# Reordered loads, waits and halo projections in the first phase of an eight-core pre-norm attention and feed-forward layer

**Profiler page.** How to read it: one execution, slowest core, us unless ns; L and a number is a source line. 1 busy time by engine, 2 the same in 40 slices (tenths; PEclk the granted TensorE clock), 3 DMA queues, 4 the chain that set the end, 5 groups by cost and what they waited for, 6 DMA issues and landing times.

```text
span 2769.8 us, 104471 instructions; the slowest of 8 cores (2754.7 to 2769.8 us)
## 1 busy us (share of the span) xinstructions
PE 2442.1 (88%) x48107; PEld 1427.1 (52%) x48107; DVE 799.5 (29%) x1257; ACT 2243.4 (81%) x2698; POOL 105.2 (4%) x112
## 2 busy tenths in 40 slices
PE   3999686999899989999999999889898988877998
PEld 1445443556565555565555555555555554443443
DVE  3656564112122211222112111111111110116665
ACT  3333465899899989999999999999999999984453
POOL 1000001000000000000000000000000020002100
PEclk9999899999999999999999999999999999998999
DMA  9310585231322142132034122212312262010101
GB/s 209 114 62 17 163 286 192 107 124 41 86 95 85 32 132 79 48 103 82 29 109 147 50 78 105 84 53 94 116 49 71 98 127 41 3 48 15 61 39 54
DMA packets 69624, 244.37 MB, mean 88 GB/s; under 512 B 21828, under 2 KB 28100, under 8 KB 52808
## 3 DMA queue, kind: packets, MB, share of 16 engines
q1 hardware_dynamic: 32936, 185.26, 18.9%
q0 software_dynamic: 36256, 52.43, 8.5%
HBM read 214.61 MB, written 41.94 MB: 93 GB/s over the span
## 4 chain that ended last, share of the span: by engine, by line
ACT 47%; PE 42%; DVE 5%; issue 3%; DMA 2%; SPq 0%; POOL 0%; DVEq 0%; ACTq 0%; POOLq 0%
ACT Pr L1128 46%; PE PS L878 7%; PE PS L857 7%; PE PS L913 7%; PE PS L701 4%; PE PS L685 4%; PE PS L887 3%; PE PS L995 2%; PE PS L986 2%; DVE bst L330 2%; PE PS L976 2%; PE PS L951 2%; DVE vst L357 1%; DMA wkq<-w_qk 1%; DMA hm<-hmask 1%
## 5 line engine op out<-in xcount | busy, mean ns | idle before, releaser
L1128 ACT ACTIVATE Pr<-PS 128x912 bf16<-128x912 f32 x2304 | 1921.6, 971 | 97.6 <-PE PS L857 97.2
L857 PE MATMUL PS<-qT,kT 64*128 64x228 bf16 x9216 | 714.3, 262 | 131.8 <-ACT Pr L1128 124.6
L878 PE MATMUL PS<-Pr,Vp 128*32 128x228 bf16 x18432 | 752.7, 264 | 34.9 <-DMA Vp<-v_d 14.0
L887 PE MATMUL PS<-Pr,f 128*32 128x228 bf16 x9216 | 623.5, 259 | 4.9 <-issue 4.9
L857 PEld LDWEIGHTS PS<-qT,kT 64*128 64x128 bf16 x9216 | 322.6, 94 | 586.4 <-ACT Pr L1128 506.9
L878 PEld LDWEIGHTS PS<-Pr,Vp 128*32 128x32 bf16 x18432 | 403.7, 95 | 187.8 <-issue 155.0
L913 PE MATMUL PS<-xTg,wkq 128*32 128x512 bf16 (+1 forms) x4704 | 310.2, 370 | 18.7 <-DMA wkq<-w_qk 11.7
L484 DVE TENSOR_SCALAR kT<-PS,bqk_s 128x512 bf16<-128x512 f32 x112 | 84.1, 751 | 702.2 <-PE PS L913 702.2
L887 PEld LDWEIGHTS PS<-Pr,f 128*32 128x32 bf16 x9216 | 252.2, 98 | 9.8 <-issue 9.5
L685 PE MATMUL PS<-wvB,xTg 128*128 128x512 bf16 x648 | 159.2, 394 | 25.2 <-ACT xTg L1059 25.2
L504 DVE RECIPROCAL vd<-PS 128x228 f32<-128x228 f32 x72 | 114.0, 1583 | 197.1 <-PE PS L922 197.1
(11 more groups left out here) (146 smaller groups left out, 1619.5 us busy)
## 6 DMA issues: line engine op xcount, KB each, us to landing
xTg<-xT_d SPq DMA_DIRECT2D x112, 1024.0 KB, 4.9
Vp<-x_k SPq DMA_DIRECT2D x12, 2048.0 KB, 13.6
xT_d<-xTg SPq DMA_DIRECT2D x16, 1024.0 KB, 5.7
v_d<-vst POOLq DMA_DIRECT2D x32, 512.0 KB, 4.9
Vp<-v_d POOLq DMA_DIRECT2D x32, 512.0 KB, 7.7
kT<-x_k SPq DMA_DIRECT2D x4, 2048.0 KB, 10.1
E<-x_k SPq DMA_DIRECT2D x3, 2048.0 KB, 12.1
y<-Vp SPq DMA_DIRECT2D x12, 512.0 KB, 2.7
```

The costliest lines, as they stand in the source:

```text
L857: m = e.matmul(PS[:, o:o + CW], kT[64 * h:64 * h + 64, k0:k0 + 128], qT[64 * h:64 * h + 64, qs:qs + CW], start=True, stop=True, tile_posit ...
L878: m = e.matmul(PS[32 * q:32 * q + 32, 3072:3072 + CW], Vp[:, v0 + 32 * q:v0 + 32 * q + 32], Pr[:, a:a + CW], start=(t == 0 and kb == 0), s ...
L887: m = e.matmul(PS[32 * q:32 * q + 32, 3072 + CW:3072 + 2 * CW], f16[:, kb:kb + 1].broadcast_to((128, 32)), Pr[:, a:a + CW], start=False, s ...
L1128: a = e.activation(out=Pr[:, 912 * (i % 6):912 * (i % 6) + 912].rearrange("p (h m) -> p h m", h=2), in_=bank(2 * (i % 3), 2).rearrange("p ...
```

**Timings so far.**

- time, median of 3 runs: 2774.5 us (2770.39 to 2947.0)
- the profiled execution's own time: 2772.34 us
- span of the slowest core: 2769.8 us (cores 2754.7 to 2769.8)
- TensorE busy: 2442.1 us, 88%
- ScalarE busy: 2243.4 us, 81%
- VectorE busy: 799.5 us, 29%
- exponentials of the scores, ScalarE: 2304 of 971 ns, 1921.6 us
- chain that ended last: ScalarE 47%, TensorE 42%, VectorE 5%, DMA 2%
- mean granted TensorE clock: 0.981 to 0.984

**Computes.**

```python
# x = x + attn(layernorm(x)); x = x + ffn(layernorm(x))
v = x @ w_v + b_v
wq, wk = split(x @ w_wqk + b_wqk)                      # per window of 64 tokens
wattn = softmax(wq @ wk.T * SCALE + w_bias)            # w_bias depends on the key alone
wout = wattn @ v_window
q, k = split(x @ w_qk + b_qk)
attn = softmax(q @ k.T + g_bias)                       # all 8192 keys, g_bias depends on the key alone
out = (wout + attn @ v) @ w_out + b_out
# ffn, with x_prev the token before
xr = mu_r * x + (1 - mu_r) * x_prev;  xk = mu_k * x + (1 - mu_k) * x_prev
y = sigmoid(xr @ W_r.T) * (square(relu(xk @ W_k.T)) @ W_v.T)
```

**Change tried.**

- The ten small tables are issued by ScalarE's queue at its start, not by SyncE behind the first x. VectorE takes the statistics of group 0 before it waits for them. The four blocks of the first x have a semaphore each, and each block's statistics wait for that block.
- GpSimd issues the first half of w_v, and then waits for all of the first x before it issues the other weights.
- TensorE's value projections wait for `xTg` per block of 128 tokens, not per group.
- In the own groups, projection 12 goes ahead of the first windowed scores, and the last windowed transpose of a group is done after the first value projection of the next.
- The 16 halo projections (64 columns) go before group 4's value projections, and the x loads into `E` and `kT` wait only for them.
- In groups 6 to 15 the square root of the group after is issued behind the last `xTg` copy, not ahead of it.
- The first pair's V is loaded in quarters with a semaphore each; three quarters are issued after the store of group 13, the last one when all stores have landed. The values of a pair wait for their quarter.

```diff
-SU = [26 * g for g in range(5)] + [127 + 5 * i for i in range(12)]
+SU = [0, 26, 52, 78, 120] + [127 + 5 * i for i in range(12)]
...
         def sync_program(e):
             for j in range(4):
                 e.dma_start(out=x_blk(0, j), in_=g_["x_k"][128 * j:128 * (j + 1), :]
-                            ).then_inc(s_x[0], 16)
-            for dst, nm in ((gbs, "gb"), (idb, "ident"), (sel, "sel"), (bqk, "bqk"), (bwqk, "bwqk"),
-                            (bv2, "bv"), (mur, "mur"), (muk, "muk"), (wb1, "wbv"), (hm, "hmask")):
-                e.dma_start(out=dst[:, :], in_=g_[nm]).then_inc(s_cst, 16)
+                            ).then_inc(s_x0[j], 16)
...
                     else:
-                        e.wait_ge(s_um, SU[4] + 20)
+                        e.wait_ge(s_um, SU[4])
...
         def vector_sweep(e):
+            for j in range(4):
+                vector_stats(e, 0, j)
             e.wait_ge(s_cst, 16 * 10)
...
-            for j in range(4):
-                vector_stats(e, 0, j)
             e.wait_ge(s_gmt, 1)
...
             for g in range(NOWN):
                 u0 = SU[g]
-                e.wait_ge(s_xe, 4 * (g + 1))
                 for j in range(4):
+                    e.wait_ge(s_xe, 4 * g + j + 1)
                     tensor_v(e, u0 + j, g, j, 0)
+                    if j == 0 and g > 0:
+                        tensor_tl(e, g - 1, 7)
...
                 for s in range(10):
+                    if g == 0 and s == 0:
+                        e.wait_ge(s_ww1, 32)
+                    if s == 0:
+                        tensor_lp(e, u0 + 12, g, wwq, 4, 0, 512)
                     if s < 8:
                         tensor_ls(e, g, s)
...
+            e.wait_ge(s_xe, 20)
+            for i in range(16):
+                tensor_lp(e, SU[3] + 26 + i, NOWN, wwq if i < 8 else wwk, i % 8, 448, 64)
+            tensor_tl(e, 3, 7)
             g, u0 = NOWN, SU[NOWN]
-            e.wait_ge(s_xe, 4 * (g + 1))
             for j in range(4):
+                e.wait_ge(s_xe, 4 * g + j + 1)
                 tensor_v(e, u0 + j, g, j, 0)
                 tensor_transposes(e, g + 1, j)
-            for i in range(16):
-                tensor_lp(e, u0 + 4 + i, g, wwq if i < 8 else wwk, i % 8, 448, 64)
...
             for g in range(NOWN + 1, NG):
                 u0 = SU[g]
-                e.wait_ge(s_xe, 4 * (g + 1))
                 for j in range(4):
+                    e.wait_ge(s_xe, 4 * g + j + 1)
                     tensor_v(e, u0 + j, g, j, 0)
...
         def tensor_values(e, n):
...
-            if k == 0 and c == 0:
-                e.wait_ge(s_vp[p % 2], 64 * (p // 2 + 1))
...
             for t in ts:
                 i = TPP * p + TPC * c + t
+                if c == 0 and t % 8 == 0:
+                    e.wait_ge(s_vp[p % 2][t // 8], 16 * (p // 2 + 1))
...
         def scalar_sweep(e):
+            for dst, nm in ((idb, "ident"), (gbs, "gb"), (sel, "sel"), (bqk, "bqk"), (bwqk, "bwqk"),
+                            (bv2, "bv"), (mur, "mur"), (muk, "muk"), (wb1, "wbv"), (hm, "hmask")):
+                e.dma_start(out=dst[:, :], in_=g_[nm]).then_inc(s_cst, 16)
...
                     if j < 3:
                         scalar_norm(e, g + 1, j + 1)
-                    if j == 3 and g + 2 < NG:
-                        scalar_root(e, g + 2)
                     scalar_xt(e, g + 1, j)
+                if g + 2 < NG:
+                    scalar_root(e, g + 2)
...
             e.dma_start(out=w_half(wvB[:, :], 0), in_=d_half("w_v", 0, 0)).then_inc(s_wv0, 16)
+            for j in range(4):
+                e.wait_ge(s_x0[j], 16)
             for i, w in enumerate((wwq, wwk)):
                 e.dma_start(out=w_half(w, 0), in_=d_half("w_wqk", 1024 * i, 0)).then_inc(s_ww0, 16)
...
-
-            e.wait_ge(s_nm, 4 * 13)
+                if g == 13:
+
+                    e.wait_ge(s_nm, 4 * 13)
+                    e.wait_ge(s_vs[0], 16 * 8)
+                    e.wait_ge(s_vs[1], 16 * 8)
+                    pool_vload(e, 0, (0, 1, 2))
             e.wait_ge(s_vs[0], 16 * 10)
             e.wait_ge(s_vs[1], 16 * 10)
-            pool_vload(e, 0)
+            pool_vload(e, 0, (3,))
```

More of the change, by code:

```diff
@@ L165, in build_program @@
         s_cst = sem("s_cst")
+        s_x0 = [sem("s_x0_%d" % i) for i in range(4)]
         s_gm, s_gmt, s_f, s_ini = sem("s_gm"), sem("s_gmt"), sem("s_f"), sem("s_ini")
@@ L178, in build_program @@
         s_tl, s_tle = sem("s_tl"), sem("s_tle")
-        s_vp = [sem("s_vp0"), sem("s_vp1")]
+        s_vp = [[sem("s_vp%d_%d" % (i, k)) for k in range(4)] for i in range(2)]
         s_xl = [sem("s_xl0"), sem("s_xl1")]
@@ L323, in vector_stats @@
             if j == 0:
-                e.wait_ge(s_x[x_slot(g)], 16 * ((4 if g == 0 else 1) + x_use(g)
-                                                + (3 if x_slot(g) == 0 and g > 0 else 0)))
+                if g > 0:
+                    e.wait_ge(s_x[x_slot(g)], 16 * (x_use(g) + (0 if x_slot(g) == 0 else 1)))
                 if g >= 2:
                     e.wait_ge(s_nm, 4 * (g - 1))
+            if g == 0:
+                e.wait_ge(s_x0[j], 16)
             c = 3 * (4 * g + j)
@@ L444, in vector_sweep @@
                         vector_lnorm(e, 8 * g + s - 1)
+            for i in range(16):
+                u = SU[3] + 26 + i
+                e.wait_ge(s_um, u + 1)
+                if i == 0:
+                    e.wait_ge(s_ls, 28)
+                e.tensor_scalar(out=Fb[:, 64 * i:64 * (i + 1)], in0=bank(u % 3)[:, 0:64],
+                                scalar1=bwqk[:, i:i + 1], scalar2=None, op0=AL.add).then_inc(s_ev, 1)
             g, u0 = NOWN, SU[NOWN]
@@ L448, in vector_sweep @@
                 vector_v(e, u0 + j, g, j, 0, j == 3)
-            for i in range(16):
[L450 to L455, removed]
+            e.wait_ge(s_um, u0 + 5)
             e.wait_ge(s_lv, 32)
-            e.tensor_copy(out=lvb[1][:, 512 * 3:512 * 4], in_=bank((u0 + 20) % 3)).then_inc(s_ev, 1)
-            vector_k(e, u0 + 21, g)
-            vector_q(e, u0 + 22, g)
+            e.tensor_copy(out=lvb[1][:, 512 * 3:512 * 4], in_=bank((u0 + 4) % 3)).then_inc(s_ev, 1)
+            vector_k(e, u0 + 5, g)
+            vector_q(e, u0 + 6, g)
             e.wait_ge(s_lv, 33)
@@ L780, in tensor_sweep @@
                 for s in range(10):
+                    if g == 0 and s == 0:
+                        e.wait_ge(s_ww1, 32)
+                    if s == 0:
+                        tensor_lp(e, u0 + 12, g, wwq, 4, 0, 512)
                     if s < 8:
                         tensor_ls(e, g, s)
-                    if g == 0 and s == 0:
-                        e.wait_ge(s_ww1, 32)
                     if g == 0 and s == 3:
@@ L789, in tensor_sweep @@
                     for f in FILL[s]:
+                        if f == 12:
+                            continue
                         if f < 16:
@@ L799, in tensor_sweep @@
                         tensor_lv(e, g, s - 1)
-                    if s >= 2:
+                    if 2 <= s <= 8:
                         tensor_tl(e, g, s - 2)
+            e.wait_ge(s_xe, 20)
+            for i in range(16):
+                tensor_lp(e, SU[3] + 26 + i, NOWN, wwq if i < 8 else wwk, i % 8, 448, 64)
+            tensor_tl(e, 3, 7)
             g, u0 = NOWN, SU[NOWN]
-            e.wait_ge(s_xe, 4 * (g + 1))
             for j in range(4):
+                e.wait_ge(s_xe, 4 * g + j + 1)
                 tensor_v(e, u0 + j, g, j, 0)
                 tensor_transposes(e, g + 1, j)
-            for i in range(16):
-                tensor_lp(e, u0 + 4 + i, g, wwq if i < 8 else wwk, i % 8, 448, 64)
-            e.wait_ge(s_ev, u0 + 20)
+            e.wait_ge(s_ev, u0)
             e.wait_ge(s_le, 32)
@@ L817, in tensor_sweep @@
             i.then_inc(s_ls, 1)
[L818 to L821, removed]
+            tensor_v(e, u0 + 4, g, 3, 1)
+            tensor_kq(e, u0 + 5, g, 128, 0, 512)
+            tensor_kq(e, u0 + 6, g, 0, 508, 4)
+            e.wait_ge(s_ev, u0 + 5)
             e.wait_ge(s_lnm, 32)
@@ L1062, in scalar_xt, with scalar_tle @@
                          func=AF.Copy).then_inc(s_xe, 1)
+        def scalar_tle(e, n):
+            g, half, j = n // 8, n // 4 % 2, n % 4
+            e.wait_ge(s_tl, n + 1)
+            e.activation(out=O3[:, 4 * half:4 * half + 4, 512 * g + 128 * j:512 * g + 128 * (j + 1)],
+                         in_=PS16[:, 7168:7680].rearrange("p (c t) -> p c t", c=4),
+                         func=AF.Copy).then_inc(s_tle, 1)
         def scalar_group(e, g):
@@ L1069, in scalar_group @@
                     scalar_norm(e, g, j + 1)
+                if j == 0 and 2 <= g <= NOWN:
+                    scalar_tle(e, 8 * (g - 2) + 7)
                 scalar_xt(e, g, j)
@@ L1100, in scalar_sweep @@
                         scalar_root(e, g + 2)
[L1101 to L1107, removed]
+                    if 2 <= s <= 8:
+                        scalar_tle(e, 8 * g + s - 2)
```

(7 more changed lines are left out.)

**Outcome.** Faster: a run takes 0.64% less time than it did.

The changed kernel takes 0.9936 of the time of the kernel before (95% interval 0.9912 to 0.996), 2753 to 2762 us against 2770 to 2779: some 18 us less, where 60 were forecast. In some executions of every kernel here the cores of one die had a lower granted clock and took longer; they are left out, and in the profile with the later groups as before, where cores 4 to 7 were such, cores 0 to 3 alone are read. The profiled span of the slowest core went from 2769.8 to 2752.3 us.

A forecast was written before the change was run, and what follows sets the result against it. The change was taken to act only in the sweep, the first 471 us, ahead of a phase paced by ScalarE's exponentials. Gains of 11, 6, 10, 20 and 13 us summed to 60, giving 2715 us, range 2697 to 2740.

The forecast's parts named there:

- The first V load: End of sweep: TensorE's 14.0 us wait for Vp mostly goes, three quarters of V coming before the sweep ends; 13 us.
- The start: Start of sweep: earlier statistics and projections, but unchanged total to load on saturated DMA engines; about 11 us, not 20.
- Groups 5 to 15: Later sweep: with a wait per block, VectorE's chain alone closes the 13.28 us cycle near 11.3; 20 us over ten groups.
- The halo projections put first: Halo: projections ahead of four value projections issue the load into E, which VectorE's statistics await, about 10 us earlier; 10 us.
- The own groups: Own groups: per-block waits, moved projection and moved last transpose fill gaps of 1 to 2 us each; about 6 us.
- the strongest way to the other side: Sweep: DMA stays the limit, held-back weights land 10 us later, starving TensorE; later groups keep 13.3 us; about 2785 us.

**Why the prediction was wrong.**

The direction was right and the size was not: 2715 us in a range of 2697 to 2740 was forecast, by a sum of 60 us; about 18 were measured (22 on the mean of the eight cores' times). The main cause of what was gained is the earlier load of the first V, 15 us of the attention phase's lead. The main cause of what is missing is that the later groups, counted at 20 us, gave 0.9, and that the start, counted at 11, lost 4.3. By the means over the eight cores:

- **The first V load, forecast 13 us, brought 15.** TensorE had waited 13.3 to 16.3 us for V; with the quarters it does not. With this load alone put back as it was, the mean of the eight cores' times rose by 15.8 us of the 22 gained, and the slowest core's time by 0.33% (9 us), half of the gain of 0.64%. The step was right, wait and size.
- **The start, with tables and statistics earlier, forecast 11 us, brought a loss of 4.3.** The step was that the total to load is unchanged and so the last weights land when they did. The first projection does start earlier, by 6.6 us, and so do the x loads and the xT_d store that follow the computation. They take their share of full DMA engines (busy share 1.05 to 1.10 from 20 to 80 us) while the weights are still coming, and the second half of w_wqk, which had landed at 65.4 us on average, lands at 75.1: TensorE waits 10 to 13 us. With the weights issued at once the wait stayed; with one x load (group 3) also held behind them it fell to 0.4 to 3.8 us, the time fell by 0.4% and the mean of the cores by 9 us. I also looked at the load of w_v, the last in the line, and missed that w_wqk would be needed before it: the second half of w_v landed at 82.1 us on core 4, the slowest one, and was used at 94.4.
- **Groups 5 to 15, forecast 20 us, brought 0.9.** This is the step that failed most: that with a wait per block the VectorE chain alone would close the cycle, at 11.3 us. TensorE executes in program order, and behind the freed value projection stands the transpose of the next group, which needs VectorE's statistics, ScalarE's square root and the normalised block. The wait moved there, 2.4 us instead of 2.7. At full clock the usual cycle fell from 13.3 to 12.7 us, but the clock fell for a while in 40 of the 72 cycles of all cores instead of 31 (behind the pause a projection then takes 3.1 us instead of 1.9), and the mean cycle went from 13.9 to 13.8 us. With the edits to these groups taken back the time did not rise. With the transposes one block later the cycle fell to 12.0 to 12.5 us on half of the cores, with single cycles of 11.1, the time by 0.4% (11 us) and the mean of the cores by 8.5 us; with seven eighths of the xT_d store left out nothing moved. The DMA share, forecast at 0.9, was 0.91 from 320 to 380 us and 0.67 from 380 to 440 us on core 4, 0.79 over both. I also took 13.28 us, one cycle, for all: on core 4 four of eight cycles took 13.28 and the other four 13.6 to 14.9, and the mean over the cores was 13.9.
- **The halo projections put first, forecast 10 us, brought 5.4.** The load of the next x that waits for them is issued 12.4 us earlier, but VectorE had waited only 3.2 to 6.6 us for it, 4.7 on average; now it starts on the statistics straight from its own halo work, without a wait. The step that failed counted the earlier issue as the gain, and not the wait that it ends.
- **The own groups, forecast 6 us, brought 7.1** over three groups (each cycle 59.5 to 57.1 us). The gaps that the moved projection and the moved transpose were to fill, ahead of the first windowed scores and of the last windowed transpose, had cost 1.1 to 1.2 us each in these groups on core 4, and they are gone. The edits to these groups were not taken back one by one.
- Of the 24.1 us by which the attention phase was ahead, 21.7 are left in the mean span and 17.5 in that of the slowest core; the cores lie 19 us apart instead of 15. Why they spread was not isolated.

The case named as the strongest way to the other side came true in both of its observations, weights that land 10 us later and later groups that keep their cycle, though not by its cause: the weights landed just as late when they were not held back. The time stayed 28 us below the 2785 named there, as the V load and the own groups gave what they were counted for.

**What to carry to other kernels.**

Taking a wait away from an engine that works in program order shows what the instruction behind it waits for: follow the chain from the new first blocker before counting the wait as gained, and take the mean over several cycles, not one pair of rows. Where DMA engines are full, computation that starts earlier also issues its own loads earlier, and they can delay what it needs next; hold back a load that nobody waits for yet. An earlier transfer gains about what its reader had waited: 5.4 us for a wait of 4.7 and 15.0 for one of 14.4 here, on average over the cores, however much earlier it was issued.

**What the runs showed of the hardware.**

- Ten small tables, 0.5 to 64 KB, issued from a queue of their own between 1.05 and 8.1 us, landed with the last at 28.14 us while the DMA share was 0.85 (0 to 20 us) and 1.10 (20 to 40 us); the last one, of 0.5 KB, took some 21 us.
- The granted clock fell to 0.50 behind a pause of TensorE of no more than 2.4 us (397.75 to 400.13 us), though not behind every such pause: one of 2.47 us ahead of the transposes at 329.16 us was followed by matmuls at full speed (1.89 us for eight).
- With the transposes one block later, cores 0 to 3 kept a mean cycle of 12.0 to 12.5 us and cores 4 to 7 one of 13.2 to 13.4, with the same program; VectorE's waits for DMA in these cycles were 6.3 to 11.2 us on the first four and 14.8 to 19.3 on the others, in the one profile taken of it.
